# A perceiver kernel without the zero products of three early stages

## The chip, the cores and the metric

The kernel runs on the 8 cores of one Trainium2 chip. Each core takes 4 of the 32 sequences of the batch, 128 rows of 256 numbers, through the whole network; the cores do not talk to each other. The time is that of the slowest core, in microseconds (us). TensorE's clock has two levels in the profile, 1.2 and 2.4 GHz; the granted clock is told as a share of 2.4 GHz, so 0.50 is the lower level and 1.00 the upper.

## The reference, cut to what matters

Twelve stages are added to a residual x, each behind a layer norm. The change touches the second, the third and the fourth. They are, with n(x) the norm of x:

```
# second: gated linear recurrence
x = x + scan(alpha, beta * sigmoid(n @ W_in + b_in) * n)      # h_t = alpha_t * h_(t-1) + ..., along the 32 tokens
    alpha = exp(-8 * softplus(forget_lambda) * sigmoid(n @ W_gate + b_gate))
    beta  = sqrt(1 - alpha**2 + 1e-6)
# third: Hadamard feed-forward, 256 -> 1024 -> 256
h = fwht(n * SU_ug) / 64
x = x + (fwht(silu(h @ W_gate.T * s_gate) * (h @ W_up.T * s_up) * SU_dp) / 64) @ W_down.T * s_down
# fourth: latent cross attention, 16 heads, with rotary embeddings
q = einsum('bshk,hkq->bshq', (n @ Wq.T) per head, w_kc_q), rotated
...                                                           # scores against a rotated context, softmax, output
```

All products are in fp32. A zero product computes nothing of this: it multiplies zeros by zeros into a PSUM bank that holds nothing at that time.

## The kernel before, in words

Every engine has one hand-written list of instructions, in the order in which the stages are called in `program`; the engines meet by semaphores alone. The stages run one after the other: cross attention (`x0`), the recurrence (`a0`), the Hadamard feed-forward (`f0`), the first latent attention (`x1`), a similarity stage (`s1`), a small attention (`a1`), and so on to `q3`. Products out of the weights that do not depend on x (the folds of the latent attentions, L773) are spread over the list where TensorE has room; `FILL` at the end of the file says which unit stands at which point.

A layer norm (`LayerNorm`) runs over four engines. VectorE takes the statistics (L116, L118) and adds the small constant (L120), GpSimd takes the power −0.5 (L130), VectorE writes the normed rows xn (L124), TensorE transposes them in two pieces (L144) and ScalarE copies the result to SBUF as xnT (L156). TensorE therefore has nothing of the norm to do until xn is written.

The recurrence: TensorE makes the gates (L420), ScalarE opens them (L473, L477), VectorE squares (L545), ScalarE takes the root (L482), VectorE scans (L558, two halves). TensorE carries x into a bank (L1752) and adds the turned scan to it (L457, two products for each half). The Hadamard feed-forward: norm, signs and sums on VectorE (L684 to L687), the rotation by one product (L622, two halves), a copy (L657), and then eight steps of gate and up products (L420), ScalarE's silu (L662), VectorE's product (L692) and the down products (L630). The latent attention: norm, then 16 query products of 128 columns (L420) for each of four groups, each followed by products with the rotation.

`warm(pe, n, bank)` (L1759) issues n products of a 128x128 by a 128x512 block of bf16 zeros into a bank. It stands at many points of TensorE's list, between waits on semaphores that other engines raise on the way, so that TensorE runs some products while it waits. `LayerNorm` takes `counts`, four numbers of such products: ahead of the statistics, behind their first step, behind the added constant, and behind the power. With `counts` unset the norm's part on TensorE is the wait for xn and the transposes alone. Loads are issued by the sync queue in the order of `Feed`, and a slot of a ring is loaded again when the product that read it has raised its semaphore.

Of the kernel before, what the change touches and what calls it, by code (L numbers as in the profile page):

```python
# [33 lines left out]
class Feed:  # L34


    def __init__(self, nc, ctx):
        self.slots = {r: ctx.enter_context(nc.sbuf_tensor(f"ring_{r}", [P, n, width], F32)) for r, (n, width) in RINGS.items()}
        self.loaded = {r: [nc.alloc_semaphore(f"{r}{k}_loaded") for k in range(n)] for r, (n, _) in RINGS.items()}
        self.sum = {r: [0] * n for r, (n, _) in RINGS.items()}  # L40
        self.items, self.order, self.groups, self.freed, self.booked = {r: [] for r in RINGS}, [], {}, {}, {}
        self.nc = nc
# [51 lines left out]
def sems(nc, prefix, names):  # L94
    return {n: nc.alloc_semaphore(f"{prefix}_{n}") for n in names.split()}


class LayerNorm:
# [33 lines left out]
    def tensor(self, pe):  # L132
        g, s, k = self.g, self.s, self.k
        if self.counts:
            g.warm(pe, self.counts[0], self.bank)
            pe.wait_ge(s["aggr"], 3 * k + 1)
            g.warm(pe, self.counts[1], self.bank)
            pe.wait_ge(s["aggr"], 3 * k + 3)
            g.warm(pe, self.counts[2], self.bank)
            pe.wait_ge(s["rstd"], k + 1)  # L140
            g.warm(pe, self.counts[3], self.bank)
        pe.wait_ge(s["normed"], k + 1)
        for c in range(2):
            mm = pe.transpose(g.PS[:, 5, c * P:(c + 1) * P], self.xn[:, c * P:(c + 1) * P], g.ident)  # L144
        mm.then_inc(s["turned"], 1)
# [272 lines left out]
def accumulate(pe, out, pairs):  # L418
    for n, (lhsT, rhs) in enumerate(pairs):
        mm = pe.matmul(out, lhsT, rhs, start=(n == 0), stop=(n == len(pairs) - 1))  # L420
    return mm


class GatedRecurrence:
# [10 lines left out]
    def tensor(self, pe):  # L435
        g, s = self.g, self.s
        g.feed.wait(pe, "a0")
        self.ln.tensor(pe)
        self.ln.wait(pe)
        for gate in (1, 0):  # L440
            w = g.w["a0gate"] if gate else g.w["a0in"]
            for m in range(2):
                accumulate(pe, self.gate_bank(gate, m), [(w[:, c, m * P:(m + 1) * P], g.xnT[:, c, :]) for c in range(2)]
                           ).then_inc(s["gated"], 1)
        pe.wait_ge(g.f0.s["kept"], 4)
        g.fill_tensor(pe, "a0.gates")
        g.fill_tensor(pe, "a0.scan")
        g.warm(pe, 3, 2)
        pe.wait_ge(s["opened"], 4)
        g.carry(pe, self.total, self.kept)  # L450
        pe.wait_ge(s["squared"], 1)
        g.warm(pe, 3, 2)
        pe.wait_ge(s["rooted"], 1)
        g.warm(pe, 3, 2)
        for c in range(2):
            pe.wait_ge(s["scanned"], c + 1)
            mm = pe.matmul(self.total[:, c * P:(c + 1) * P], self.HT[:, c, :], g.ident, start=False, stop=(c == 1))  # L457
        mm.then_inc(s["turned"], 1)
# [105 lines left out]
class HadamardFFN:  # L564
# [3 lines left out]
    BANKS = (6, 3, 2, 7)  # L568

    def __init__(self, g):  # L570
        self.g, self.ln = g, LayerNorm(g, counts=(0, 2, 2, 1))
        self.s = sems(g.nc, "f0", "turned kept butterfly signed mixed scaled gate up silu mult down")
        self.xs, self.mix, self.hx = [g.scratch("f0_" + n, [P, 2, TOK]) for n in ("xs", "mix", "hx")]
        self.t1, self.t2 = [g.scratch("f0_" + n, [P, self.J, D]) for n in ("t1", "t2")]
        self.scl, self.y = g.scratch("f0_scl", [P, 2, self.J]), self.xs[:, :, :].rearrange("p c n -> p (c n)")

        self.sg, self.h = g.at_sc[:, :].rearrange("p (j n) -> p j n", n=TOK), g.at_PT
        g.adds += 1
        g.total = g.X[:, :], (g.s["added"], g.adds), False
# [31 lines left out]
    def tensor(self, pe):  # L611
        g, s = self.g, self.s
        for k in range(self.J // 2):
            g.feed.book(("f0", k), (P, 0, g.ins["f0stream"][k]))
        g.fill_tensor(pe, "f0.start")
        self.ln.tensor(pe)
        g.fill_tensor(pe, "f0.turned")
        g.feed.place("kv")
        g.feed.place("kvt")
        g.warm(pe, 3, 2)  # L620
        pe.wait_ge(s["mixed"], 2)
        pe.matmul(g.PS[:, 4, 0:D], g.had, self.mix[:, :, :].rearrange("p c n -> p (c n)"), start=True,  # L622
                  stop=True).then_inc(s["turned"], 1)
        pe.wait_ge(s["kept"], 5)

        def down(j):
            if j == 0:
                pe.wait_ge(s["butterfly"], 18)
            pe.wait_ge(s["mult"], j + 1)
            return pe.matmul(g.PS[:, 5, D:2 * D], self.h[:, j, :], self.t2[:, j, :], start=(j == 0), stop=(j == self.J - 1))  # L630

        for j in range(self.J):
            if j % 2 == 0:
                W = g.feed.take(pe, ("f0", j // 2))
            w = W[:, (j % 2) * 512:(j % 2 + 1) * 512]
            if j >= 2:
                pe.wait_ge(s["silu"], j - 1)
                pe.wait_ge(s["mult"], j - 1)
            accumulate(pe, g.PS[:, j % 2, 0:P], [(w[:, c * P:(c + 1) * P], self.hx[:, c, :]) for c in range(2)]
                       ).then_inc(s["gate"], 1)  # L640
            mm = accumulate(pe, g.PS[:, 2 + j % 2, 0:P],
                            [(w[:, 256 + c * P:256 + (c + 1) * P], self.hx[:, c, :]) for c in range(2)])
            mm.then_inc(s["up"], 1)
            if j % 2:
                g.feed.free(("f0", j // 2), s["up"], j + 1)
            if j >= 1:
                down(j - 1)
        down(self.J - 1).then_inc(s["down"], 1)
# [206 lines left out]
class LatentAttention:  # L855
# [4 lines left out]
    def __init__(self, g, r, fold, rope):  # L860
        self.g, self.r, self.rope, self.fold = g, r, rope, fold
        self.Qm, self.Dm, self.slot = fold.Qm, fold.Dm, {}
        self.s, self.ln = g.la, LayerNorm(g, counts=(2, 2, 2, 1) if r == 0 else None)
        self.q0, self.NQ = (0, 4) if r == 0 else (4, 2)
        self.kept, self.total = g.adds, g.PS[:, 0, 0:D]
        g.adds += 1
        g.total = self.total, (self.s["y"], r + 1), True
# [1307 lines left out]
```

## Time and profile before

| | before |
|---|---|
| time, two runs | 349.41 and 350.34 us, median 349.88 |
| the profiled execution | 349.19 us |
| its spans, cores 0 to 7 | 340.2, 345.6, 347.2, 346.5, 345.0, 340.7, 342.7, 347.4 us |
| core 7: TensorE matmul, weight load | 299.1 us (86%), 200.5 us (58%) |
| core 7: VectorE, ScalarE, GpSimd | 158.7 us (46%), 117.3 us (34%), 39.2 us (11%) |
| core 7: zero products | 96 instructions, 25.7 us |
| DMA | 52.68 MB, 152 GB/s on average |

A span is the time from a core's first to its last instruction; what lies around it is in the time and not in the span. Busy times are sums over the whole span, in which stages with different limits lie; TensorE's share counts zero products as work.

### The profile page before, as it was taken

How to read it: one execution, taken by the hardware profiler on the slowest of the kernel's cores; microseconds unless marked ns; L12 is line 12 of the kernel's file. 1: busy time of each engine (PE TensorE's matmuls, PEld its weight loads, DVE VectorE, ACT ScalarE, POOL GpSimd, SP SyncE). 2: the span in 40 equal slices, each digit the busy share in tenths (PEclk: the TensorE clock that was granted, in tenths of full speed). 3: DMA queues.
4: the chain of work that ended last, by engine and by line, in shares of the span. 5: the costliest groups of instructions: out<-in, count | busy, mean ns of one | idle time of the engine just before them, and what ended most of it. 6: DMA issues, size and time to landing. Idle time of an engine off the chain costs nothing.

```text
span 347.4 us, 4829 instructions; the slowest of 8 cores (340.2 to 347.4 us)
## 1 busy us (share of the span) xinstructions
PE 299.1 (86%) x1835; PEld 200.5 (58%) x1835; DVE 158.7 (46%) x375; ACT 117.3 (34%) x277; POOL 39.2 (11%) x60
## 2 busy tenths in 40 slices
PE   1988789899898598779999979896999988999973
PEld 1556277697566325544656756573677776675621
DVE  2557724277571656241234112215974114735474
ACT  1126332124682451222641323242222434840321
POOL 2004798000000100000000000020000000001010
PEclk9999989999999879859999999998999998999997
DMA  7999885148000899207866898800798800000000
GB/s 147 305 337 233 220 247 173 31 102 249 0 2 0 291 187 332 105 4 241 277 207 241 286 296 223 294 0 0 181 254 288 287 2 0 2 1 2 0 3 15
DMA packets 20000, 52.68 MB, mean 152 GB/s; under 512 B 3398, under 2 KB 5672, under 8 KB 19368
## 3 DMA queue, kind: packets, MB, share of 16 engines
q1 hardware_dynamic: 19976, 52.36, 51.4%
q8 instruction: 15, 0.25, 0.3%
q14 instruction: 9, 0.07, 0.1%
HBM read 52.22 MB, written 0.13 MB: 151 GB/s over the span
## 4 chain that ended last, share of the span: by engine, by line
PE 71%; DVE 11%; ACT 6%; DMA 4%; issue 3%; SPq 2%; POOL 1%; DVEq 0%; ACTq 0%
PE PS L420 28%; PE PS L1299 5%; DMA ring_wide<-in_x3wide 3%; PE PS L1759 2%; PE PS L994 2%; PE PS L902 2%; PE PS L1009 2%; PE PS L980 2%; PE PS L814 2%; PE PS L937 2%; PE PS L319 2%; PE PS L289 2%; PE PS L1172 2%; PE PS L1292 1%; SPq L84 1%
## 5 line engine op out<-in xcount | busy, mean ns | idle before, releaser
L420 PE MATMUL PS<-ring_stream,xnT 128*128 128x352 f32 (+1 forms) x136 | 55.9, 557 | 0.0
L420 PEld LDWEIGHTS PS<-ring_stream,xnT 128*128 128x128 f32 x136 | 27.1, 203 | 20.3 <-issue 14.5
L130 POOL TENSOR_TENSOR ln_rstd<-ln_var_eps,consts 128x1 f32<-128x1 f32 x13 | 7.1, 549 | 241.7 <-DVE ln_var_eps L120 241.7
L1299 PE MATMUL PS<-ring_stream,at_PT 128*128 128x256 f32 (+1 forms) x118 | 28.0, 379 | 0.0
L1416 DVE SCALAR_TENSOR_TENSOR f_h<-PS,f_p,f_sg 128x176 f32<-128x176 f32 (+1 forms) x24 | 11.7, 515 | 34.2 <-PE PS L420 34.1
L1759 PE MATMUL PS<-zeros 128*128 128x512 bf16 x96 | 25.7, 381 | 1.8 <-DVE q_am L1708 0.9
L1299 PEld LDWEIGHTS PS<-ring_stream,at_PT 128*128 128x128 f32 (+1 forms) x118 | 21.3, 190 | 2.3
L1335 ACT ACTIVATE f_sg<-PS 128x352 f32<-128x352 f32 (+1 forms) x17 | 9.0, 527 | 34.0 <-PE PS L420 30.2
L1104 DVE TENSOR_REDUCE la_nmx<-PS 128x2 f32<-128x514 f32 x16 | 11.1, 692 | 17.5 <-PE PS L937 17.4
L116 DVE BATCH_NORM_STATS2 ln_stats<-PS 128x6 f32<-128x256 f32 x9 | 3.9, 432 | 29.9 <-PE PS L1009 13.3
L1759 PEld LDWEIGHTS PS<-zeros 128*128 128x128 bf16 x96 | 7.9, 100 | 14.0 <-DVE q_am L1708 1.9
L1342 ACT ACTIVATE at_PT<-PS 128x256 f32<-128x256 f32 (+1 forms) x17 | 8.2, 485 | 21.8 <-PE PS L1292 21.8
L1053 ACT ACTIVATE la_P<-PS,la_nmx 128x257 f32<-128x257 f32 x32 | 14.9, 475 | 1.4 <-DVE la_nmx L1104 1.4
L1091 DVE TENSOR_TENSOR at_Kbd<-PS,w_qrope 96x512 f32<-96x512 f32 x16 | 9.9, 679 | 9.1 <-PE PS L902 9.1
L368 DVE TENSOR_TENSOR at_Kbd<-PS,consts 128x1024 f32<-128x1024 f32 (+2 forms) x9 | 11.7, 1332 | 4.2 <-PE PS L420 4.2
L937 PE MATMUL PS<-KVT,la_QT 64*128 64x257 f32 x64 | 11.3, 429 | 1.4 <-ACT la_P L1053 1.3
L980 PE MATMUL PS<-consts,la_P 128*128 128x128 f32 x64 | 10.5, 287 | 1.9 <-DVE la_P L1112 1.9
L773 PE MATMUL PS<-ring_fold 128*64 128x256 f32 x64 | 9.6, 397 | 3.0 <-DMA ring_wide<-in_x3wide 2.2
L1061 ACT ACTIVATE at_PT<-PS 128x512 f32<-128x512 f32 x16 | 9.6, 597 | 5.2 <-PE PS L980 5.1
L156 ACT ACTIVATE xnT<-PS 128x256 f32<-128x256 f32 x10 | 3.8, 384 | 21.7 <-PE PS L144 21.7
L841 ACT ACTIVATE x_D<-PS 128x256 f32<-128x256 f32 x8 | 3.1, 384 | 23.8 <-PE PS L802 18.9
L1292 PEld LDWEIGHTS PS<-consts,f_h 128*128 128x128 f32 (+1 forms) x59 | 7.4, 139 | 6.0 <-issue 4.9
(312 smaller groups left out, 558.6 us busy)
## 6 DMA issues: line engine op xcount, KB each, us to landing
ring_stream<-in_f1stream SPq DMA_DIRECT2D x24, 512.0 KB, 5.0
ring_stream<-in_f2stream SPq DMA_DIRECT2D x18, 352.0 KB, 5.5
ring_stream<-in_x1wide SPq DMA_DIRECT2D x8, 448.0 KB, 5.3
ring_stream<-in_f2stream SPq DMA_DIRECT2D x9, 384.0 KB, 5.3
ring_fold<-in_x1down SPq DMA_DIRECT2D x4, 640.0 KB, 14.3
ring_fold<-in_x3down SPq DMA_DIRECT2D x8, 320.0 KB, 8.0
ring_wide<-in_x3wide SPq DMA_DIRECT2D x8, 320.0 KB, 7.7
ring_fold<-in_x3narrow SPq DMA_DIRECT2D x8, 288.0 KB, 9.7
```

Source lines behind the costliest of these rows:

```text
L368: ins = v.tensor_tensor(self.Kbd[:, m, at:at + nb, :].rearrange("p b (h s) -> p b h s", s=S), k.unsqueeze(2).to_broadcast([R, nb, self.HPC ...
L420: mm = pe.matmul(out, lhsT, rhs, start=(n == 0), stop=(n == len(pairs) - 1))
L773: mm = pe.matmul(ps[r * DC:(r + 1) * DC, :], W[:, at + 320 * r:at + 320 * r + DC], W[:, at + 320 * r + DC:at + 320 * (r + 1)], start=True, ...
L937: mm = pe.matmul(g.PS[:, 2 * (w % 2) + r, 0:LC], g.QT[at, b, 4 * gp:4 * gp + 4, :].rearrange("d n s -> d (n s)"), g.KVT[at, b, :], start=T ...
L980: mm = pe.transpose(g.PS[:, 4 + w % 2, n * P:(n + 1) * P], g.Pr[:, w % 2, r, c * P:(c + 1) * P], g.ident)
L1053: ins = a.activation(g.Pr[:, w % 2, r, :], g.PS[:, 2 * (w % 2) + r, 0:LC], ACT.Exp, bias=g.nmx[:, w % 2, r:r + 1], accum_out=g.lsm[:, w % ...
L1091: ins = v.tensor_tensor(g.rt[:, q % 2, n, :].rearrange("p (k s) -> p k s", s=S), g.PS[0:HQ, 2 * (q % 2) + src, :].rearrange("p (k s) -> p ...
L1104: v.tensor_reduce(g.nmx[:, w % 2, :], g.PS[:, 2 * (w % 2):2 * (w % 2) + 2, 0:LC], AXX, ALU.max, negate=True).then_inc(s["mx"], 1)
L1292: mm = pe.transpose(g.PS[0:cw, 4, i * P:(i + 1) * P], self.h[:, n % 2, at:at + cw], g.ident)
L1299: mm = pe.matmul(self.total, self.hT[0:cw, n % 2, i, :], w[0:cw, i * D:(i + 1) * D], start=False, stop=(n == self.N - 1 and i == len(self. ...
L1416: ins = v.scalar_tensor_tensor(out=h[:, at], in0=up[:, at], scalar=self.p[:, e:e + 1], in1=sg[:, at], op0=ALU.mult, op1=ALU.mult)
L1759: pe.matmul(self.PS[:, bank, :], self.zeros[:, 0:P], self.zeros[:, :], start=True, stop=True)
```

## The change

Four edits on TensorE's list. The recurrence loses its three groups of three zero products, and the two waits (`squared`, `rooted`) that stood between them. The Hadamard norm loses its `counts` (0, 2, 2, 1), so its five zero products and the waits between them. The rotation loses the three ahead of it. The norm of the first latent attention (r == 0) loses its `counts` (2, 2, 2, 1), seven zero products and their waits. The other engines' lists are as before.

```diff
@@ GatedRecurrence.tensor
         g.fill_tensor(pe, "a0.scan")
-        g.warm(pe, 3, 2)
         pe.wait_ge(s["opened"], 4)
         g.carry(pe, self.total, self.kept)
-        pe.wait_ge(s["squared"], 1)
-        g.warm(pe, 3, 2)
-        pe.wait_ge(s["rooted"], 1)
-        g.warm(pe, 3, 2)
         for c in range(2):
             pe.wait_ge(s["scanned"], c + 1)
@@ HadamardFFN.__init__
-        self.g, self.ln = g, LayerNorm(g, counts=(0, 2, 2, 1))
+        self.g, self.ln = g, LayerNorm(g)
@@ HadamardFFN.tensor
         g.feed.place("kvt")
-        g.warm(pe, 3, 2)
         pe.wait_ge(s["mixed"], 2)
@@ LatentAttention.__init__
-        self.s, self.ln = g.la, LayerNorm(g, counts=(2, 2, 2, 1) if r == 0 else None)
+        self.s, self.ln = g.la, LayerNorm(g)
```

## Rows read from the trace of the kernel before

**Rows 1.** The cores: span from first to last instruction, mean granted clock.

```profile
core 7: 347.4 us, clock 0.955
```

**Rows 2.** The chain of waits, core 7, 36 to 64: start us, us, what.

```profile
39.76 1.19 PE PS L1759 x5
```

**Rows 3.** Core 7, instructions of L1759: duration in ns (min/median/max), first and last start.

```profile
L1759 PE MATMUL PS<-zeros x96: 376/379/390, 33.1 to 339.8; 128*128 128x512 bf16 x96
```

**Rows 4.** Order of time, core 7, 33 to 46: start us, us, engine, line, operation.

```profile
33.71 0.59 PE L1752 MATMUL PS<-X,consts 128*128 128x256 f32 x2
...
37.46 0.49 PE L457 MATMUL PS<-consts,a_hT 128*128 128x128 f32 x2 [1.00 <-DVE a_hT L558]
38.26 0.49 PE L457 MATMUL PS<-consts,a_hT 128*128 128x128 f32 x2 [0.31 <-DVE a_hT L558]
...
39.69 1.25 PE L1759 MATMUL PS<-zeros 128*128 128x512 bf16 x5
...
40.28 0.54 DVE L124 TENSOR_SCALAR xn<-PS,ln_mean_var,ln_rstd 128x256 f32<-128x256 f32 x1 [0.33 <-POOL ln_rstd L130]
...
40.88 0.44 PE L144 MATMUL PS<-consts,xn 128*128 128x128 f32 x2
...
44.61 0.70 PE L622 MATMUL PS<-f_mix,consts 128*128 128x256 f32 x2 [1.52 <-DVE f_mix L687]
...
45.78 3.09 PE L420 MATMUL PS<-f_hx,ring_stream 128*128 128x128 f32 x16 [0.47 <-ACT f_hx L657]
```

**Rows 5.** Order of time, core 7, 58 to 65: the latent norm, the first queries.

```profile
58.52 1.08 PE L773 MATMUL PS<-ring_fold 128*64 128x256 f32 x8
...
61.41 0.41 DVE L124 TENSOR_SCALAR xn<-X,ln_mean_var,ln_rstd 128x256 f32<-128x256 f32 x1 [0.67 <-POOL ln_rstd L130]
...
61.88 0.44 PE L144 MATMUL PS<-consts,xn 128*128 128x128 f32 x2
...
62.79 2.05 PE L420 MATMUL PS<-xnT,ring_stream 128*128 128x128 f32 x16 [0.47 <-ACT xnT L156]
```

**Rows 6.** Stretches, core 7: length, busy us (instructions) by engine, PEclk, DMA share, GB/s.

```profile
33.30:36.30 3.00, 2.49 (x11) 0.88 (x9) 2.37 (x5) 2.27 (x4) 3.00 (x5) 1.00 0.76 200
...
43.50:46.50 3.00, 1.42 (x8) 1.02 (x9) 1.06 (x2) 1.37 (x3) 3.00 (x6) 1.00 1.04 283
46.60:50.00 3.40, 3.40 (x17) 3.22 (x16) 0.70 (x2) 0.73 (x2) 3.24 (x5) 0.50 0.84 216
60.40:63.40 3.00, 2.47 (x12) 1.16 (x13) 0.72 (x3) 0.38 (x1) 0.55 (x1) 1.00 0.00 0
...
145.60:155.80 10.20, 7.59 (x15) 3.82 (x15) 4.28 (x18) 2.47 (x4) 0.55 (x1) 0.50 0.00 0
```

**Rows 7.** The same stretches, zero products alone: length, PE and PEld busy, PEclk.

```profile
33.30:36.30 3.00, 2.06 (x9) 0.50 (x7) 1.00 0.76 200
...
60.40:63.40 3.00, 1.42 (x5) 0.34 (x5) 1.00 0.00 0
```

**Rows 8.** One stretch of core 4, columns as in rows 6.

```profile
35.20:38.80 3.60, 3.53 (x13) 1.63 (x14) 1.66 (x6) 0.60 (x1) 1.78 (x3) 0.53 1.02 293
```

**Rows 9.** Order of time, core 4, 35 to 40.

```profile
35.27 0.80 PE L457 MATMUL PS<-consts,a_hT 128*128 128x128 f32 x2 [0.31 <-DVE a_hT L558]
...
35.99 1.98 PE L773 MATMUL PS<-ring_fold 128*64 128x256 f32 x8
...
37.60 0.54 DVE L124 TENSOR_SCALAR xn<-PS,ln_mean_var,ln_rstd 128x256 f32<-128x256 f32 x1 [0.33 <-POOL ln_rstd L130]
...
37.90 1.63 PE L1759 MATMUL PS<-zeros 128*128 128x512 bf16 x5
...
39.37 0.38 PE L144 MATMUL PS<-consts,xn 128*128 128x128 f32 x2
```

**Rows 10.** Order of time, core 7, at the lower clock, 144 to 150.

```profile
145.66 1.22 PE L335 MATMUL PS<-w_a1o,at_aoT 64*128 64x256 f32 x2
...
149.02 0.69 PE L144 MATMUL PS<-consts,xn 128*128 128x128 f32 x2 [2.14 <-DVE xn L124]
```

## The prediction

> **What bounds the kernel now.** I read the cores first: the time is that of the slowest, core 7, with a span of 347.4 us [rows 1]; the profiled execution took 349.19 us, so 1.79 us lie around the span. Next the chain of waits. Through the three stages of the change it alternates: in the recurrence, the Hadamard rotation and the two norms it runs along VectorE, ScalarE and GpSimd with short TensorE pieces between, in the Hadamard FFN's eight steps and in the first latent attention it lies almost wholly on TensorE. It names zero products once, 1.19 us in the Hadamard norm [rows 2]. There are 96 zero products in the kernel, 379 ns each at the full clock [rows 3]; the change takes out 24 of them (9 in the recurrence, 5 in the Hadamard norm, 3 in the rotation, 7 in the latent norm).
>
> Then the order of time on core 7. Without the zero products TensorE has nothing from the end of the carried sum (33.71 + 0.59) to the first turned half of the scan at 37.46, which waits for VectorE's scan. In the Hadamard norm five zero products end at 40.94; the normed rows are ready at 40.28 + 0.54 = 40.82, and their transposes start at 40.88. The rotation's product at 44.61 waits for VectorE with TensorE idle for 1.52 us [rows 4]. In the latent norm the normed rows are ready at 61.82 and the transposes start at 61.88; the queries follow at 62.79 [rows 5].
>
> Last the stretches with the granted clock. It stands at 1.00 (2.4 GHz) in all of this but one piece: 46.6 to 50.0, where it is 0.50 (1.2 GHz) and TensorE is busy throughout. Ahead of that fall TensorE was busy for 1.42 of 3.00 us. At 33.3 to 36.3 and 60.4 to 63.4 it was busy for 2.49 and 2.47 of 3.00 us, and the clock held [rows 6]; but 2.06 and 1.42 us of those were zero products [rows 7]. What is left is 0.43 and 1.05 us, less than ahead of the fall. So I expect the clock to fall after the recurrence's thin piece and again in the latent norm, and the zero products are what kept it.
>
> **What the edits are worth by themselves.** The 9 products of the recurrence lie in front of a wait for the scan, and TensorE still stood idle for 1.00 us behind them; taking them out gains 0. What hides them is the chain of square, root and scan on VectorE and ScalarE. The same holds for the 3 of the rotation (cover: VectorE's signs and sums, with 1.52 us of idle left) [rows 4]. The 5 and the 7 of the norms end when the normed rows come: 0.06 us between ready and start in both norms [rows 4, 5], so 0 again, and at most some 0.1 us either way. Were VectorE's cover gone, each group would cost its own length, 0.8 to 1.4 us. The waits removed with them (for the statistics, the root, the squares) are on TensorE's queue alone and are all followed by a later wait that stays; nothing else waits for them. No wait is added. No DMA is issued, moved or removed; the sync queue waits for TensorE's fold products and Hadamard steps to free its slots, so its loads come as much later as these do. GpSimd's order stays.
>
> **What the lower clock costs.** Core 4 shows it, because its own clock fell in this very place: 0.53 granted on average from 35.2 to 38.8 [rows 8]. There the second pair of the scan's turns took 0.80 us, against 0.49 on core 7, and the eight fold products 1.98 us [rows 9].
>
> - *Scan's second pair*, on the chain: 0.80 − 0.49 = +0.31 us. The first pair lies under the scan's second half.
> - *Fold products behind it*: they would end near 38.26 + 0.80 + 1.98 = 41.0 us; the normed rows come 0.31 later than now, at 41.13. Hidden, by 0.1 us. The next fold's eight lie under ScalarE and VectorE until the rotation, 3 us; hidden.
> - *Norm's transposes*: core 7's own pair at the lower clock (149.02) took 0.69 us [rows 10], against 0.44: +0.25 us.
> - *Rotation's product*: 0.70 us at the full level; the nearest row of two 256-column products at the lower one took 1.22 us [rows 10]. So between 0 and +0.52. I take 0: the doubled folds and transposes fill TensorE well from 38 to 43.5, and a filled stretch is what gave the clock back at 50.0.
> - *Hadamard steps*: the low piece at 46.6 is there already, and the rotation stays as thin as before, so I keep one such piece: 0. Bounds: −1.7 if it goes away (3.40 us at half speed cost half of that) and +1.7 if a second one like it follows [rows 6].
> - *Latent norm and first queries*: no row shows the clock low there. Low bound 0 (it holds). High bound: the transposes +0.25 and 16 query products at the lower level; the row for the same shape and count is the Hadamard's 3.09 us, in which the clock fell 0.8 us after its start, against 2.05 for the queries now: +1.04 [rows 4, 5]. With the fall ahead of the first product it would be about 1.5 by the same row (0.8 us of it were at full speed, so 0.5 more), and with the products after it up to 2. I take +1.04, because the fall at 46.6 also came 1.5 to 2 us behind the thin piece, that is, in the middle of such a group.
>
> Sum: 0.31 + 0.25 + 1.04 = +1.60 us. On the profiled execution 349.19 + 1.60 = 350.8. This execution lies 0.69 below the median shown (349.88 of two runs); the middle one of the three executions is 349.41, and from it the sum gives 351.0, which is my number.
>
> One rule speaks for a smaller loss. The Trainium skill (TensorE: Matmul & The Clock Gate, section "Why this matters for your kernels") tells the author to leave no idle gaps between bursts of matmuls, as idleness is what takes the clock down. Taken at its word, with only the longest unbroken gap deciding, the recurrence falls and the latent norm, whose gap is shorter, need not, and the sum would be +0.56 instead of +1.60. The trace does not agree with that reading: the fall at 46.6 came behind gaps of 1.52 us at most.
>
> **Rivals.**
>
> - *Only the longest gap counts.* After the change the recurrence has 3.2 us without a product (34.3 to 37.46), the latent norm 2.3 us (59.6 to 61.88) [rows 4, 5]. If only the first takes the clock down, the cost is 0.31 + 0.25: 349.41 + 0.56 = 350.0. Against it: the fall at 46.6 had gaps of 1.52 us. For it: that fall is one case. Chance 0.10.
> - *The change does nothing to the time.* The clock holds, or falls only where nothing waits: 349.4. Against it: at 33.3 to 36.3 the work left is 0.43 of 3.00 us, a third of what preceded a fall [rows 6, 7]. Chance 0.08.
> - *The zero products delay real work.* On core 4 they did: normed rows ready at 38.14, five zero products from 37.90 in 1.63 us, transposes only at 39.37, 1.23 us late [rows 9], and the chain of waits counts 1.19 us of them on core 7 [rows 2]. If that were the rule: 349.4 − 1.2 = 348.2. Against it: on core 7 the transposes come 0.06 us behind the rows [rows 4], and core 4 is not the slowest. Chance 0.07.
> - *The clock stays down, and it is slower by more than can be told.* Place: the Hadamard steps, from 46.6 on. If the clock, low since about 36, does not come back at 50.0 but only behind the steps, the 8.5 us from 50.0 to the fold products at 58.52 [rows 5], nearly all the steps' products, run at half speed: +8.5, and with the 1.6 above 349.4 + 10.1 = 359.5. It decides at 50.0. For it: at 145.6 the clock stayed low for 10.2 us. Against it: TensorE was busy for 7.59 of those 10.20 us, with waits between, but for 3.40 of 3.40 us ahead of the return at 50.0 [rows 6], and the steps' products stay as dense. Chance 0.04.
>
> **How the numbers follow.** My forecast, both places fall, has the remaining chance, 0.71, and its own range: from 349.9 (the sum with two thirds of the steps' low piece gone: 1.60 − 1.1 = 0.5) to 353.4 (0.31 + 0.25 + 0.52 for the rotation + 1.7 for a second low piece + 1.25 for the latent norm with its transposes = 4.0, on 349.41). The later stages' clock falls will shift too, by up to a microsecond either way, which these ends include. The range to hold 8 in 10 takes in the first two rivals below it: 349.2 to 353.4. A measurement of this kernel can tell about 2% from no change: faster means under 342.9, slower over 356.9. All cases but the last lie within: 0.94. Slower 0.04, faster 0.02 for what I do not see.
>
> **What would show it.** In the profile of the changed kernel: 72 zero products; on the slowest cores a granted clock of 0.50 from about 36 us, where it was 1.00; the scan's second pair at 0.8 us and the Hadamard norm's transposes at 0.69; fold products at 2 us whose end does not delay the transposes; a low piece again at the Hadamard steps' start, of 3.4 us; a fall within a few us of the latent norm and its first 16 query products at 3 us instead of 2.05. I am wrong if the clock holds at 36 or in the latent attention, if the steps run low for more than one such piece, or if the norms' transposes now start earlier against their rows than 0.06 us.

## The result and the profile after

The changed kernel took 354.18 us (median of 11 executions) against 349.88 before (median of 10 executions); the ratio is 1.0119, 95% interval 1.0080 to 1.0158, slower by more than its uncertainty and within 2%. The prediction, 351.0 with 349.2 to 353.4, had the sign right and the size too small: +1.6 us, where 0.0119 of 349.88 is +4.2. Single executions of most kernels here, the kernel before included, are some per cent longer, with a lower granted clock on some cores; the ratios leave these out.

The profiled execution took 355.03 us, 5.84 more than before. The cores (span, mean granted clock); core 7 stood at 0.955 before [rows 1]:

```profile
core 3: 349.1 us, clock 0.939
core 4: 353.2 us, clock 0.916
core 7: 351.6 us, clock 0.931
```

The slowest is now core 4. The stages below are measured from one norm's first statistics instruction (L116) to the next norm's:

| stage | before, core 7 | after, core 4 | before, all cores | after, all cores |
|---|---|---|---|---|
| start and first cross attention | 26.98 | 24.97 | | |
| recurrence | 11.81 | 12.12 | 11.81 to 12.12 | 11.96 to 12.12 |
| Hadamard feed-forward | 21.12 | 21.14 | 19.79 to 21.17 | 21.12 to 21.71 |
| first latent attention | 51.17 | 54.06 | 51.16 to 51.32 | 52.40 to 54.07 |
| similarity, small attention | 35.84 | 36.56 | 35.82 to 38.53 | 36.28 to 38.40 |
| second feed-forward | 55.18 | 55.00 | | |
| second cross attention | 17.97 | 22.69 | 15.68 to 18.35 | 16.94 to 22.69 |
| next stage | 17.10 | 17.09 | | |
| the rest | 110.24 | 109.58 | | |
| span | 347.4 | 353.2 | | |

In these two executions, one of each kernel, two stages hold the loss: the first latent attention, which the change touches (+2.89), and the second cross attention, which it does not (+4.72). Core 4's earlier start, ahead of any edit, gives 2.01 back.

**Recurrence and Hadamard stage.** TensorE's rows in order of time, core 4 (start us, us, engine, line, operation; idle before and its releaser in brackets), to be laid beside [rows 4]:

```profile
31.05 0.70 PE L1746 MATMUL PS<-X,consts 128*128 128x256 f32 x2
35.45 1.59 PE L452 MATMUL PS<-consts,a_hT 128*128 128x128 f32 x4 [3.70 <-DVE a_hT L553]
36.98 1.98 PE L767 MATMUL PS<-ring_fold 128*64 128x256 f32 x8
39.18 0.69 PE L144 MATMUL PS<-consts,xn 128*128 128x128 f32 x2 [0.23 <-DVE xn L124]
42.91 0.70 PE L616 MATMUL PS<-f_mix,consts 128*128 128x256 f32 x2 [1.30 <-DVE f_mix L681]
44.10 3.24 PE L420 MATMUL PS<-f_hx,ring_stream 128*128 128x128 f32 x16 [0.49 <-ACT f_hx L651]
```

And the stretches of core 4 (length; busy us and instructions on TensorE, weight load, VectorE, ScalarE, GpSimd; granted clock; DMA share; GB/s):

```profile
34.50:41.30 6.80, 5.61 (x22) 2.83 (x22) 4.28 (x10) 0.98 (x2) 4.71 (x8) 0.50 0.99 186
41.40:44.40 3.00, 1.21 (x6) 0.60 (x5) 1.44 (x2) 2.35 (x4) 3.00 (x5) 1.00 1.04 189
44.70:48.10 3.40, 3.40 (x16) 3.22 (x16) 0.70 (x2) 0.73 (x2) 3.24 (x6) 0.50 1.04 212
```

TensorE stands idle for 3.70 us and the clock falls at 34.5, ahead of the scan's turns, to 1.2 GHz. The folds take 1.98 us and end at 38.96; the transposes start at 39.18 and take 0.69. By 41.4 the clock is back, so the rotation's product still takes 0.70. One low piece of 3.4 us stands at the start of the Hadamard steps, as before [rows 6]. On core 4 all of this is as it was put down, price by price, but for one: the transposes' +0.25 reached nobody. VectorE's next rows, before and after, core 7, each with a row of GpSimd:

```profile
41.58 0.73 POOL L608 TENSOR_TENSOR f_t<-f_t 128x256 f32<-128x256 f32 x1
41.78 1.30 DVE L684 TENSOR_SCALAR f_xs<-xnT,w_f0vec 128x128 f32<-128x128 f32 x2 [0.95 <-ACT xnT L156]
```

```profile
42.45 0.73 POOL L603 TENSOR_TENSOR f_t<-f_t 128x256 f32<-128x256 f32 x1
42.90 1.04 DVE L678 TENSOR_SCALAR f_xs<-xnT,w_f0vec 128x128 f32<-128x128 f32 x2 [1.20 <-ACT xnT L156]
```

It waits 0.25 us longer and its two instructions then take 0.26 less. All of that is in the first of the two, 0.62 us before and 0.36 after: started at 41.78 and at 42.90, it ends at 42.40 and at 43.26, in both kernels some 0.08 us behind the end of the GpSimd instruction shown (42.31 and 43.18). On seven cores before and on all eight after, it ends 3.6 us behind the norm's first statistics, whether the transposes were short or long. So the trace reads as if this step waited for GpSimd's instruction, which hid the transposes; no run tries that. The stage as a whole is unchanged on the cores that had a low piece there before, but for core 1: there the clock stayed low from 32.9 us for 13.7 us, into the steps, and the stage took 21.71 us instead of 21.15.

**The first latent attention.** TensorE's rows in order of time, core 4 and then core 3, beside [rows 5]:

```profile
60.19 0.44 PE L144 MATMUL PS<-consts,xn 128*128 128x128 f32 x2 [2.27 <-DVE xn L124]
61.10 3.18 PE L420 MATMUL PS<-xnT,ring_stream 128*128 128x128 f32 x16 [0.47 <-ACT xnT L156]
64.97 3.73 PE L896 MATMUL PS<-at_Vbd,ring_stream 128*96 128x128 f32 x16 [0.69 <-ACT at_Vbd L1020]
```

```profile
63.80 3.27 PE L420 MATMUL PS<-xnT,ring_stream 128*128 128x128 f32 x16 [0.47 <-ACT xnT L156]
67.77 1.99 PE L896 MATMUL PS<-at_Vbd,ring_stream 128*96 128x128 f32 x16 [0.69 <-ACT at_Vbd L1020]
```

Stretches of core 4, then of core 3:

```profile
58.80:61.80 3.00, 1.14 (x8) 0.90 (x9) 0.63 (x3) 0.38 (x1) 0.55 (x1) 1.00 0.01 6
61.79:65.20 3.41, 2.72 (x14) 2.43 (x13) 0.00 (x0) 0.60 (x1) 0.00 (x0) 0.50 0.00 0
65.20:68.62 3.42, 3.42 (x17) 3.42 (x17) 0.00 (x0) 0.00 (x0) 0.00 (x0) 0.50 0.00 0
```

```profile
64.40:67.81 3.41, 2.72 (x15) 2.43 (x13) 0.00 (x0) 0.60 (x1) 0.00 (x0) 0.50 0.00 0
```

The clock falls 0.7 us (core 4) and 0.6 us (core 3) behind the start of the first query, as forecast, and the 16 queries take 3.18 and 3.27 us instead of 2.05. On core 3 it is back for the next group of products (L896, 1.99 us at 2.4 GHz); on core 4 that group runs low too and takes 3.73. The losses are (3.27 − 2.05) = 1.22 and (3.18 − 2.05) + (3.73 − 1.99) = 2.87; the stages grew by 1.24 and 2.90. Four cores lost the one, four the other.

TensorE's work ahead of the return is alike on both, 2.72 us busy of 3.41. What differs is the moment of the fall. Core 7 shows how little is enough: its clock fell some 0.63 us behind its first query, 0.03 us later than on core 3, and stayed low twice as long.

```profile
63.66 3.23 PE L420 MATMUL PS<-xnT,ring_stream 128*128 128x128 f32 x16 [0.47 <-ACT xnT L156]
64.30:67.70 3.40, 2.71 (x14) 2.42 (x13) 0.00 (x0) 0.60 (x1) 0.00 (x0) 0.50 0.00 0
67.70:71.10 3.40, 3.40 (x17) 3.40 (x17) 0.00 (x0) 0.00 (x0) 0.00 (x0) 0.50 0.00 0
```

The clock records of the 40 cores of after and of e2, e3, e6 and e10 below, all without the latent norm's long zero products, part the same way. Counted from the start of the first query, the 15 falls from −0.60 to +0.60 us lasted 3.4 us, the 17 from +0.63 to +1.09 us lasted 6.8, and one at −1.08 lasted 10.2. The other seven cores had no fall here, and they alone had a Hadamard stage of over 22 us (22.05 to 22.16), with the clock low for 13.7 us from 33.9 to 35.6 us on.

**The second cross attention.** From the chain of waits, core 7 before and core 4 after (start us, us, what): the load that the fold unit at the head of this stage needs.

```profile
193.10 10.93 DMA ring_wide<-in_x3wide
```

```profile
195.79 11.76 DMA ring_wide<-in_x3wide
```

TensorE's rows around it, core 4 after, and one stretch:

```profile
200.19 3.62 PE L1293 MATMUL PS<-ring_stream,at_PT 128*128 128x256 f32 x16
207.79 0.65 PE L767 MATMUL PS<-ring_fold 128*64 128x256 f32 x4 [3.98 <-DMA ring_wide<-in_x3wide]
211.60 2.34 PE L1753 MATMUL PS<-zeros 128*128 128x512 bf16 x5 [0.22 <-issue]
213.73 0.63 PE L144 MATMUL PS<-consts,xn 128*128 128x128 f32 x2
```

```profile
208.57:215.40 6.83, 6.14 (x25) 4.05 (x23) 0.00 (x0) 1.49 (x5) 0.00 (x0) 0.50 1.03 299
```

The load was issued 2.69 us later and took 0.83 more, so it landed 3.5 us later. Of this, 1.75 us were there when the sync queue began the three issues ahead of it (192.73 against 190.98), as much as TensorE itself was late; the three issues then took 0.94 longer. TensorE waited for the load 3.98 us, and behind that wait the clock fell for 6.8 us. The fold, the zero products and the norm's transposes stand in this order on TensorE's list, so all of them but the fold's first four products ran at 1.2 GHz ahead of the stage's queries.

Core 4 is the worst of its kernel. Before, this load took 8.42 to 11.62 us, and TensorE waited for it 2.07 to 2.61 us on five cores, with no fall; after, it took 8.49 to 11.85 us, with waits of 1.19 to 3.98, and on three of the eight cores the clock fell (20.00, 20.52 and 22.69 us).

### The profile page after: what moved, and what is told of

Same layout as the page of the kernel before. It is cut to its first block, busy times and chain, and to the rows that moved or that the text cites. A ratio compares the mean times of both kernels' runs of the same rounds, so it can differ in the third digit from the quotient of the medians.

```text
span 353.2 us, 4773 instructions; the slowest of 8 cores (346.3 to 353.2 us)
## 1 busy us (share of the span) xinstructions
PE 300.5 (85%) x1803; PEld 203.8 (58%) x1811; DVE 157.9 (45%) x375; ACT 117.0 (33%) x277; POOL 39.3 (11%) x60
## 4 chain that ended last, share of the span: by engine, by line
PE 71%; DVE 10%; ACT 7%; DMA 5%; issue 3%; SPq 2%; POOL 1%; DVEq 0%; ACTq 0%
PE PS L420 27%; PE PS L1293 5%; DMA ring_wide<-in_x3wide 3%; PE PS L896 3%; PE PS L1753 2%; PE PS L988 2%; PE PS L808 2%; PE PS L1003 2%; PE PS L974 2%; PE PS L931 2%; PE PS L319 2%; PE PS L289 2%; PE PS L1166 2%; SPq L84 2%; PE PS L767 2%
## 5 line engine op out<-in xcount | busy, mean ns | idle before, releaser
L1753 PE MATMUL PS<-zeros 128*128 128x512 bf16 x64 | 19.0, 415 | 0.8 <-issue 0.4
L116 DVE BATCH_NORM_STATS2 ln_stats<-PS 128x6 f32<-128x256 f32 x9 | 3.9, 432 | 30.4 <-PE PS L1003 13.3
L767 PE MATMUL PS<-ring_fold 128*64 128x256 f32 x64 | 11.2, 456 | 4.8 <-DMA ring_wide<-in_x3wide 4.0
L144 PE MATMUL PS<-consts,xn 128*128 128x128 f32 x22 | 5.8, 357 | 8.1 <-DVE xn L124 8.1
L1753 PEld LDWEIGHTS PS<-zeros 128*128 128x128 bf16 x72 | 6.9, 110 | 8.8 <-issue 3.1
```

Of the source, the lines that this page charges most:

```text
L767: mm = pe.matmul(ps[r * DC:(r + 1) * DC, :], W[:, at + 320 * r:at + 320 * r + DC], W[:, at + 320 * r + DC:at + 320 * (r + 1)], start=True, ...
L1753: pe.matmul(self.PS[:, bank, :], self.zeros[:, 0:P], self.zeros[:, :], start=True, stop=True)
```

## The experiments

Ratios are to the kernel before, with 95% intervals. In the diffs the zero products are calls of `warm`. "Latent stage", "similarity to small attention" and so on are the stages of the table (without the similarity stage's first 2.08 us, the same everywhere).

**e1: the change without its latent part.**

```diff
-        self.s, self.ln = g.la, LayerNorm(g)
+        self.s, self.ln = g.la, LayerNorm(g, counts=(2, 2, 2, 1) if r == 0 else None)
```

> The changed kernel with the seven zero products of the latent norm put back; those of the recurrence, the Hadamard norm and the rotation stay out. If the latent attention's clock carries most of the loss (theory): the stage from its norm to the next returns to 51.2 to 51.3 us on all cores (before 51.16 to 51.32, changed 52.4 to 54.1), the recurrence keeps its +0.3, the Hadamard stage stays at 21.1, and the time is 350 to 351 us. Rival, the loss comes mostly from the recurrence and the Hadamard stage by shifting all that follows: 352 us or more.

Measured: 1.0002 (0.9963 to 1.0041). The recurrence takes 12.02 to 12.12 on every core, the Hadamard stage 21.13 to 21.71, the latent stage 51.16 to 51.18 on all eight. TensorE's rows of core 5:

```profile
60.75 1.43 PE L1753 MATMUL PS<-zeros 128*128 128x512 bf16 x5 [0.27 <-DVE ln_stats L116]
63.15 2.05 PE L420 MATMUL PS<-xnT,ring_stream 128*128 128x128 f32 x16 [0.47 <-ACT xnT L156]
```

The seven products of this norm hold the clock by themselves, also behind the falls at 33 to 36 us. The other 17 together are worth nothing that can be told. The second cross attention took 20.60 and 22.44 us on two cores here, so that this long form does not need the latent part; the first of the two, core 3, is only 0.3 us late by the edits.

**e2: the latent part alone.** The kernel before with the same line changed the other way.

> The kernel before without the seven zero products of the latent norm alone. Theory: the clock falls in the latent norm and stays low for 3.4 or 6.8 us, the stage takes 52.4 to 54.1 us, the time is 352 to 354 us, so nearly the whole loss of the change. Rival, the fall in the latent norm needs the earlier falls ahead of it: stage 51.2, time 349.4.

Measured: 1.0058 (1.0008 to 1.0107). Latent stage 52.52 to 52.93 on five cores, 54.06 on three; recurrence and Hadamard stage as before. So the seven products alone cost 0.0058, some 2.0 us with an interval of 0.3 to 3.8. I had expected nearly the whole loss of the change, 0.0119; it is half of it, though the two intervals overlap. The second cross attention took at most 17.70 us on any core here.

**e3: all 24 zero products and all waits kept, 8 columns instead of 512.** `warm` gets a column count.

```diff
-            pe.matmul(self.PS[:, bank, :], self.zeros[:, 0:P], self.zeros[:, :], start=True, stop=True)
+            pe.matmul(self.PS[:, bank, 0:cols], self.zeros[:, 0:P], self.zeros[:, 0:cols], start=True, stop=True)
```

> The kernel before with all 24 zero products and all waits in place, each product 8 columns wide instead of 512, so that count, order and waits stay and only the work goes. Theory, the work in them is what held the clock: stages and time as in the changed kernel, recurrence 12.1, latent stage 52.4 to 54.1, time 352 to 356 us. Rival, the waits and the place of the instructions in TensorE's queue are what mattered: as before, 349 to 350 us.

Measured: 1.0093 (1.0035 to 1.0151). Groups by line and shape (busy us, mean ns), and then TensorE's rows in the latent norm, core 4:

```profile
L1759 PE MATMUL PS<-zeros 128*128 128x512 bf16 x64 | 17.4, 381 | 1.6 <-DVE q_am L1708 0.9 <-issue 0.2
L1759 PE MATMUL PS<-zeros 128*128 128x8 bf16 x24 | 2.0, 172 | 2.5 <-ACT a_beta L482 1.1 <-DVE a_beta L545 0.5 <-POOL ln_rstd L130 0.4
```

```profile
59.01 0.18 PE L1759 MATMUL PS<-zeros 128*128 128x8 bf16 x1 [0.43 <-POOL ln_rstd L130]
60.37 2.96 PE L420 MATMUL PS<-xnT,ring_stream 128*128 128x128 f32 x16 [0.47 <-ACT xnT L156]
64.02 3.73 PE L902 MATMUL PS<-at_Vbd,ring_stream 128*96 128x128 f32 x16 [0.69 <-ACT at_Vbd L1026]
```

The 24 instructions and their waits stand where they stood, and the clock falls in the same places (latent stage longer on six cores; 51.16 and 51.17 on the two whose Hadamard stage took 22.1 us). It was the length of the products that held it, not their number nor the waits.

**e4: a delay without a fall.** The kernel before with `g.warm(pe, 15, 2)` behind the latent norm (r == 0).

> The kernel before with 15 more zero products behind the latent norm, on the path: a delay of 15 x 0.213 = 3.2 us with the clock held high (213 ns is the pace of three such products in 0.82 us less the last one's tail). It asks whether a shift alone makes the later stages slower. If it does not: 349.4 + 3.2 = 352.6 us, later stages as before (33.8, 54.5 to 55.7, 15.7 to 18.4). If it does, as the later stages of the changed kernel suggest (similarity and small attention 34.2 to 36.3, second cross attention up to 22.7): 353.5 to 356 us.

Measured: 1.0111 (1.0027 to 1.0194). TensorE's rows of core 2:

```profile
63.53 3.41 PE L1761 MATMUL PS<-zeros 128*128 128x512 bf16 x15 [0.48 <-ACT xnT L156]
66.78 1.95 PE L420 MATMUL PS<-xnT,ring_stream 128*128 128x128 f32 x16
69.42 1.99 PE L904 MATMUL PS<-at_Vbd,ring_stream 128*96 128x128 f32 x16 [0.69 <-ACT at_Vbd L1028]
210.28 0.65 PE L773 MATMUL PS<-ring_fold 128*64 128x256 f32 x4 [3.79 <-DMA ring_wide<-in_x3wide]
```

The latent stage grew by 3.15 us at the full clock, and the kernel by 3.9 (0.0111 × 352), with an interval of 1.0 to 6.8 from three executions, so that the cost of the delay beyond itself can't be told from the time. Similarity to small attention took 34.0 to 34.6 on six cores instead of 33.75, and on core 2 the second cross attention took 22.54, with the same late load. Being late at the full clock is enough for the part of similarity and small attention. For the second cross attention it is not shown: on the other seven cores TensorE waited for the load 0.98 to 2.06 us, no longer than before; in e2, whose latent stage is 1.4 to 2.9 us longer, it waited at most 1.95 us and no core had the long form; and e7, which only adds zero products and reaches this stage at 194.7 to 198.9 us instead of 195.7 to 202.1, had three falls there (19.49, 19.93 and 20.88 us).

**e5: two zero products behind the first queries.** The changed kernel, in the 0.69 us gap ahead of L896 (for r == 0, behind the first group's queries):

```diff
+            g.warm(pe, 2, 2)
```

> The changed kernel with two zero products in the wait between the first 16 query products and the products behind them, where TensorE stands for about 0.7 us until ScalarE has copied. On four of the changed kernel's cores the low piece in the latent attention lasted 3.4 us (stage 52.4 to 52.5), on four 6.8 us (stage 54.1). Theory: this idle piece, inside the low stretch, is what keeps the clock down for the longer time; filled, all cores show 3.4 us and stages of at most 52.8, and the time falls by up to 1.5 us, to about 352.5. Rival, the length goes by when the fall happens and the piece is without effect: half the cores stay at 54.

Measured: 1.0101 (1.0025 to 1.0178), four executions. Latent stage 52.40 to 52.50 on all eight cores. Core 6, rows and the low stretch:

```profile
62.94 3.38 PE L420 MATMUL PS<-xnT,ring_stream 128*128 128x128 f32 x16 [0.47 <-ACT xnT L156]
67.01 1.99 PE L896 MATMUL PS<-at_Vbd,ring_stream 128*96 128x128 f32 x16
```

```profile
63.40:66.80 3.40, 3.18 (x16) 2.81 (x15) 0.00 (x0) 0.44 (x1) 0.00 (x0) 0.50 0.00 0
```

The second half of the low piece is gone: TensorE is busy for 3.18 of its 3.40 us, where it was 2.72 of 3.41 on cores 3 and 4 after. Five cores here fell 0.90 to 1.02 us behind their first query, where without the two products every fall lasted 6.8 us; here all lasted 3.4. So behind the first query it takes both, a late fall and the gap, for the longer low piece. The whole gains nothing that can be told (1.0101 against 1.0119): the slowest core of the profiled execution, core 6, has the latest start and 36.31 us in similarity to small attention, and two others have a second cross attention of 20.09 and 20.18 us.

**e6: the late fold moved.** The changed kernel with the fold unit behind the second cross attention's queries instead of ahead of its norm:

```diff
-"x2.start": ("x3", 3, 4)
+"x2.queries": ("x3", 3, 4)
```

> The changed kernel with one fold unit of the third attention moved from ahead of the second cross attention's norm to behind its queries. In the changed kernel TensorE stood there for a load for up to 3.98 us with the norm's transposes queued behind it, and the clock fell on two to three cores (stage 20.0 to 22.7 us against 15.7 to 18.4 elsewhere). Theory, that wait on the load is what made the late loss: the stage falls to 15.5 to 16 us on all cores with no fall at its start, and the time drops by 2 to 5 us, to 349 to 352. Rival, the wait moves with the fold and stops the scores instead: stage and time unchanged.

Measured: 1.0046 (1.0012 to 1.0079). The stage takes 16.41 us on every core. TensorE's rows of core 0, and its low stretch in the latent stage:

```profile
206.54 0.44 PE L144 MATMUL PS<-consts,xn 128*128 128x128 f32 x2 [0.19 <-DVE xn L124]
207.46 1.16 PE L420 MATMUL PS<-xnT,w_x0q 128*128 128x128 f32 x8 [0.47 <-ACT xnT L156]
208.54 0.65 PE L767 MATMUL PS<-ring_fold 128*64 128x256 f32 x4
```

```profile
59.30:69.60 10.30, 9.14 (x40) 8.45 (x41) 0.97 (x2) 0.98 (x2) 0.00 (x0) 0.50 0.01 3
```

Nothing waits for the load any more. The latent stage came out at 51.17 on two cores, 52.42 and 52.61 on one each, 54.06 on three and 55.38 on core 0, where the clock fell 1.08 us ahead of the first query and stayed low for 10.2 us.

**e11: the same move in the kernel before.**

> The kernel before with one edit: the fold unit that stands at the start of the second cross attention is moved behind that stage's queries. Theory (the norm's transposes there stand behind a fold whose load comes late, 2.2 us on core 7): that stage 16.4 us on every core instead of 15.7 to 18.4, with 17.8 to 18.4 on the slowest cores, so 1.5 to 2 us less, ratio 0.993 to 0.997. Rival (the fold's time is only moved to the next thin place): the following stages take as much more, ratio 0.998 to 1.003.

Measured: 0.9979 (0.9940 to 1.0017), second cross attention 16.41 or 16.42 everywhere. The move gains 1.0119 − 1.0046 = 0.0073 in the changed kernel, some 2.6 us with an interval of 0.7 to 4.4, and 0.0021, some 0.7 us, here, which is within the noise. The difference of the two, 0.0052, has an interval of about 0.006 either way by the three runs' intervals, so that how much of the gain belongs to the change is not shown.

**e12: both repairs in the changed kernel (e5 and e6).**

> The changed kernel with both repairs: two zero products behind the first queries of the latent stage (e5), and the fold unit behind the queries of the second cross attention (e6). Theory (the loss of the change is the low piece of 6.8 or more us in the latent stage plus the late load ahead of the second cross attention): latent stage 52.4 to 52.5 us and second cross attention 16.41 us on every core, slowest span 346 to 348 us, ratio 1.000 to 1.005. Rival (the later stages take back what these two give): ratio 1.006 to 1.012 as with one repair alone.

Measured: 1.0012 (0.9968 to 1.0055), apart from the changed kernel's interval. Second cross attention 16.41 on all cores; latent stage 52.39 to 52.61 on five cores, 51.17 on two, and 53.74 on one, which I had not expected (the clock fell there 1.04 us ahead of the first query and stayed low for 6.8 us). The slowest span is 347.9. With both repairs the loss is no longer clear of noise, so the theory holds as far as this goes. The move of the fold alone may help the kernel before too; against e11 what is left is 0.0033, some 1.2 us, within the noise, with +0.3 in the recurrence and about +1.2 in the latent stage still there on most cores.

**e7, e8: the kernel before with its other thin places filled too.** e7 adds zero products ahead of and between the waits of the rotation (3 and 3 more), of the similarity stage (3, 3, 3 and 4), of the small attention (5 and 1), of two feed-forward norms (2, 2, 2, 1) and around one latent norm (2 and 2); e8 also moves the fold as in e6. Core of the diff:

```diff
+        pe.wait_ge(s["signed"], 2)
+        g.warm(pe, 3, 2)
+        pe.wait_ge(s["mixed"], 1)
+        g.warm(pe, 3, 2)
...
-        self.s, self.ln = g.ex, LayerNorm(g)
+        self.s, self.ln = g.ex, LayerNorm(g, counts=(2, 2, 2, 1))
```

> The kernel before with zero products added where its clock still falls: six more in the rotation, ten in the similarity stage and three ahead of its norm, six in the small attention, seven in each of the two experts' norms, four around the third attention's norm. If the falls there cost as this study reads them (stages 21.1 against 19.8 in the Hadamard, 33.8 for similarity and small attention with 6.8 and 10.2 us low, 41.8 with 3.4 us low, 35.0 with 3.4 us low against 33.4): 19.8, about 31, about 40.5, 33.4, and a time of 342 to 345 us. Rival, the zero products lie on the path where they are added and the clock gives nothing back: 349 to 352 us.

> The same with the fold unit moved behind the second cross attention's queries as well. Theory: that stage at 15.5 to 16 us on all cores instead of 16 to 18.4, and the time 2 to 2.5 us below the kernel with zero products added alone, 340 to 343 us. Rival as there: no gain.

Measured: e7 0.9839 (0.9743 to 0.9934) from two of its four executions, spans 337.6 to 343.6, clock 0.973 to 0.993 in place of 0.95; the two others took 361.58 and 364.67 us. e8 took 340.45 us once, spans 335.6 to 338.7, and 362.6 to 375.7 in four other executions, which gives no ratio. So I ran it again.

**e9: e8 again. e10: e8 without the zero products of the four places of the change** (in the rotation also without the six that e7 added).

> The same kernel as the filled one with the later fold (e8), for an interval. Theory (what this kernel loses is low-clock pieces behind thin stretches, and zero products placed there prevent them): a span of the slowest core of 338 to 340 us against 347 to 349, ratio to the kernel before 0.965 to 0.985; the second cross attention 16.4 us on every core, the latent norm's stage 51.3. Rival (its one short run was luck, and the filled places only move the falls): ratio 0.99 to 1.01.

> The changed kernel (zero products of the recurrence, Hadamard norm, rotation and latent norm out) with the later stages filled and the fold later as in e9. It prices the change where the later stages do not mix in. Theory (the loss comes from the three places alone: recurrence +0.30, Hadamard steps +1.35 where they held before, latent stage +1.2 to +2.9, and the later stages keep their clock): slowest span 3 to 4.5 us above that of e9, so 341 to 344 us, ratio to the kernel before 0.975 to 0.99. Rival (the low clock in the latent stage also pulls falls into the later stages that e9 does not have): similarity with small attention over 34 us and the second cross attention over 16.4, slowest span 345 us or more.

Measured: e9 361.2 to 376.3 us in all of eight executions, each with some cores at a lowered clock, so that it gives no ratio for what the filler is worth. The stretch 250 to 310 of e9, cores 5 and 6:

```profile
core 5: us, PE busy (x) PEld busy (x) DVE busy (x) ACT busy (x) POOL busy (x), PEclk, DMA share, GB/s
250.00:310.00 60.00, 58.07 (x322) 42.41 (x321) 21.86 (x58) 23.76 (x72) 0.55 (x1) 0.81 0.33 92
core 6: us, PE busy (x) PEld busy (x) DVE busy (x) ACT busy (x) POOL busy (x), PEclk, DMA share, GB/s
250.00:310.00 60.00, 56.85 (x359) 41.32 (x358) 24.52 (x64) 24.56 (x74) 2.25 (x4) 1.00 0.34 99
```

and a long stretch of core 2 in e9 and then in the one short execution of e8:

```profile
151.20:313.80 162.60, 156.69 (x726) 104.85 (x729) 53.79 (x128) 50.75 (x127) 3.95 (x6) 0.81 0.57 161
```

```profile
151.20:313.80 162.60, 154.21 (x877) 104.67 (x876) 64.02 (x152) 56.85 (x143) 5.66 (x9) 1.00 0.57 165
```

Up to 138 us e9 did what was meant: latent stage 51.17 to 51.32, no low piece of 1.2 GHz between 40 and 138 us on any core. Cores 6 and 7 have spans of 338.8 and 335.2 us, near those of e8's short execution. The six other cores were granted 0.81, neither of the two levels seen so far, for 107 to 163 us, and in the stretch shown core 2's profile has 726 matmuls where e8's has 877. The Trainium skill (TensorE: Matmul & The Clock Gate, section "Seeing it yourself") knows this level, a current limit of 13/16 of the clock on a whole die once three of its cores run dense matmuls. The trace agrees on the level; on the extent it differs, as cores 4 and 5 ran at 0.81 while cores 6 and 7 of the same die ran at 1.00. That the filler brings this level on is not shown. e10 took 345.1 us once and 356.5 to 386.1 in seven others. On cores 4 and 5, whose clock never went to 0.81, the second cross attention took 16.41 us; similarity to small attention, which lies ahead of that level, took 32.48 or 32.49 on every core, with the latent stage at 51.17 to 54.07: the falls of the change do not drag those stages along once they are filled. The best executions, 340.45 of e8 and 345.1 of e10, differ by 4.7 us, near the 3 to 4.5 expected, but that is one execution of each.

## Why the prediction was wrong

- *The zero products are worth nothing by themselves and hold the clock.* Right: e3 keeps instructions and waits and loses the clock.
- *Recurrence +0.31.* Right: 12.11 or 12.12 us on seven cores, against 11.81 or 11.82 on all but core 4 before; 11.96 on core 5. *Folds hidden by 0.1 us:* 0.22. *Rotation 0, Hadamard steps 0:* right on four of the five cores that had a low piece before (core 1: +0.56); the other three had none and got one (+1.33 to +1.36), below the slowest core's time.
- *Norm's transposes +0.25.* Right in size (0.69 against 0.44), wrong on the path: VectorE's next step was 0.26 shorter, as it ended with a GpSimd instruction in either kernel.
- *Latent norm and first queries +1.04.* **The step that failed**, a mis-sized term. The mechanism and the place are right. I took one core's likeliest value, with the fall in the first 16 products and nothing behind it. It measured +1.24 on four cores and +2.90 on four, and in time, by e2, some 2.0 us (0.3 to 3.8). The second group of products at the lower clock, "up to 2", I named as a bound and then left out of the range, whose upper end holds 1.25 for this place; with 2 there it would have ended at 349.41 + 4.78 = 354.2. Two of the sums were off as well: 1.04 and 0.25 make 1.29, not 1.25, and 0.8 us at the full clock become 1.6, so that a fall ahead of the first product costs about 1.8, not 1.5 (core 1 of e12 took 3.78 us for its 16 queries, +1.73). Over the 40 cores of after, e2, e3, e6 and e10 this stage took 51.2 us on 7, 52.4 to 52.9 on 15, 54.1 on 17 and 55.4 on one. With 18 of 40 at 54.1 or more, an execution on eight cores mostly has such a core, though it need not be the slowest: after, core 6 with 52.40 has a span of 351.5 us, core 2 with 54.06 has 348.6.
- *Later stages up to a microsecond either way.* The second failure: the sum has nothing for them. Similarity to small attention took some 0.5 us more on most cores, and the second cross attention up to 22.69. I had written that the loads come as much later as TensorE does; the load that counts landed 3.5 us later on core 4 than on core 7 before, while TensorE reached its wait 1.75 us later (203.81 against 202.06), and the longer wait brought a fall of its own. Moving the fold out of the way gained some 2.6 us (e6). How much of this wait comes from the change and how much is the luck of single cores stays open: the stage has its long form, with a fall, on one to three cores in after, e1, e3, e4, e5 and e7, with and without a delay, on none in e2, and on none of the eight of the one trace of before.
- *Only the longest gap counts* (350.0): refuted. The norm's gap of 2.27 us, below the recurrence's 3.70, was followed by a fall on all eight cores. *Nothing* (349.4) and *real work delayed* (348.2): refuted for the change as a whole, which is slower beyond its interval; e1 and e2 are not below the kernel before either. *Clock stays down in the steps* (359.5): refuted; it was back after 3.4 us, on core 1 at 46.6 us.

Open: why the moment of the fall decides how long it lasts, and why the gap matters for a late one. Open, too, why the sync queue's three issues and the load took 0.94 and 0.83 us longer on core 4.

## What to carry to other kernels

Where a term has two or three possible sizes and the time is that of the slowest of eight cores, let the range at least hold the largest, not the likeliest of one core. Before you take filler out of a thin stretch, look at the group behind the first one and at the gap between the two: two zero products there kept every low piece at 3.4 us in e5, and all but one in e12. Look also at every late stage whose work waits for a load: moving one fold unit behind the queries that it held up gave back some 2.6 us. Whether filling everything pays is not settled: e7's gain rests on two executions, and in the profiled executions of e9 and e10 six of eight cores ran for over 100 us at a third level of TensorE's clock.

## What the runs showed of the hardware

Zero products of 8 columns (172 ns in the profile's rows) did not keep the clock where those of 512 (379 ns) did. The low level lasted 3.4, 6.8 or 10.2 us behind the same norm, with the same instructions, and which of these went by the moment of the fall: 3.4 us from 0.60 us ahead of the first query to 0.60 us behind it, 6.8 us from 0.63 to 1.09 us behind it. With two zero products in the gap of 0.69 us behind the queries, falls at 0.90 to 1.02 us lasted 3.4 us too. A VectorE instruction in the Hadamard stage took 0.62 or 0.36 us and ended in both cases some 0.08 us behind the same GpSimd instruction. In the filled kernel (e9) the granted clock stood at 0.81 for 162.6 us at a stretch on cores 2 and 3, and set in at different times on different pairs of cores.
